# Attention on Trainium2: twelve depthwise taps on VectorE in the dilated stage, four score banks, and a later read

## The chip, the cores and the metric

The kernel runs on all 8 cores of one Trainium2 chip. Two cores share one of four images, and each writes half of its rows; the second gets the image and the filters turned by 180 degrees, so that all cores run the same program. There is no traffic between cores. The metric is the device time in microseconds of the slowest core.

## The reference

Four layers over `x` of shape (4, 96, 56, 56). Only the first, and in it the attention, is touched:

```python
x = x + _dw(x, pos_w, pos_b, 1)                  # 3x3 depthwise
y = _ln(x, n1_w, n1_b)
qkv = _conv1x1(y, qkv_w, qkv_b)
lepe = _dw(qkv[:, 2 * c:], lepe_w, lepe_b, 2)    # 5x5 depthwise on v: 25 taps
q, k, v = (r[0], r[1] * scaling, r[2])           # 3 heads of 32 channels
v = _na(q, k, v, 7, 1)                           # local: each query sees a 7x7 window
v = _na(q, k, v, 9, 6)                           # dilated: a 9x9 window with stride 6
res = v + lepe
x = x + _conv1x1(res, op_w, op_b)
x = x + ffn(_ln(x, n2_w, n2_b))                  # 96 -> 384 -> 96 with gelu
```

Then follow a state-space scan layer, and twice linear attention with a quantised feed-forward layer; they hold some 1,000 of the 1,359 us and stay as they are.

## The kernel before

Channels lie on partitions. `front` (L269 to L358) loads `x` into the padded `XPF`, computes the 3x3 term (five taps on VectorE through `taps_dve`, L259, four on TensorE through diagonal matrices `posD`), the norm, and q, k, v into `Q`, `Kp`, `Vp`. GpSimd has zeroed `Q`, `Kp`, `Vp` and `V1` whole by memsets (L293), since `Kp` and `Vp` have a border of 6 and 4 pixels that the windows read; ScalarE and VectorE wait for these memsets before they write q, k and v.

`attention(which, ...)` runs twice. The local stage (`which == 1`) has T = 28 tiles of 8x14 queries with 280 keys; the dilated stage (`which == 2`) has T = 36 tiles of 100 queries with 100 keys, one for each residue of the stride 6 in rows and columns. The local result goes to `V1`, the dilated one to `RES`.

Each engine runs its own loop over n, and the engines meet in semaphores only. In round n:

- GpSimd copies the queries of tile n+2 (`place`, L489) and the values of tile n+1 (`gather`, L483), and spreads the inverse sums of tile n-1 over 96 columns (`spread_out`, L495).
- TensorE computes `scores(n)`: three masks (L523), then three heads (L525). A head's mask waits until the exponential that read its bank is done (`exped`). Then `turn(n-1)` transposes values (L537) and exponentials (L544); it waits for `r_kept` of tile n-2. Then `turn_r(n-2)` (L553) and `mix(n-2)` (L563), which waits in `read_out` until `read(n-3)` has emptied bank 7. In the dilated stage rounds of the 5x5 convolution follow: 25 - 14 = 11 taps as diagonal matmuls (L574) for each of 7 blocks of 8 image rows, spread over five tiles as 3, 2, 2, 2, 2.
- ScalarE computes the exponentials (L603), and keeps the transposed exponentials (`keep`, L613 or L617) and the transposed inverse sums (`keep_r`, RT, L623). In the dilated stage it keeps first, in the local stage it does the exponentials first.
- VectorE takes the three maxima (`maximum`, L642), with `invert(n-1)` (L656) behind the first; in the local stage it keeps the values (`keep_values`, L649); then come the taps that are due (`tap`, L679, for the first tap of all L675), one tap over 8 image rows (448 columns) each; then `read(n-2)` (L664), which multiplies bank 7 by RT; and in the dilated stage in every fifth round `join` (L687), which adds the convolution's bank to the taps' sum `LED`.

The taps: 7 in the local stage and 7 in the dilated one for each of the 7 blocks, 49 instructions in either. `due(total, n, span)` spreads them over the rounds; in the dilated stage they end 8 tiles before the end. Each tap adds to `LED` in place and waits for the tap before it.

PSUM: in the dilated stage head h's scores are in bank h, bank 3 holds what is transposed, 4 and 5 the convolution, 7 the mix; bank 6 is free.

Of the kernel before, what the change touches and what calls it, by code (L numbers as in the profile page):

```python
# [15 lines left out]
B, C, HW = 4, 96, 56  # L16
NCORES = 8
L = HW * HW

CH = 8 * HW  # L20
NCH = L // CH
# [3 lines left out]
HEADS, HD = 3, 32  # L25
# [9 lines left out]
DT_ROWS = 2 * NS + DR + 1  # L35

POS_PE = (5, 6, 7, 8)
LEPE_FIRST, LEPE_SECOND = 7, 7
LEPE_ROUNDS = 25 - LEPE_FIRST - LEPE_SECOND
LEPE_PE = LEPE_FIRST + LEPE_SECOND  # L40
DWA_PE = tuple(range(4, 9))
# [2 lines left out]
PAD = 6  # L44
PW = HW + 2 * PAD - 2
QW = 60
# [28 lines left out]
def hybrid_kernel(nc, x, packed, ffn_packed, masks1, masks2, out):  # L75
# [16 lines left out]
    with top:  # L92
# [176 lines left out]
        def front(X, Q, Kp, Vp, V1, Q3, Kp3, Vp3, masks, SQ, XM, XP):  # L269
            with ExitStack() as tmp:  # L270
# [14 lines left out]
                @block.gpsimd  # L285
                def _(pool):
                    pool.memset(XP[:, :], 0.0).then_inc(ready, 1)
                    pool.wait_ge(loaded, 16)
                    for tap in POS_PE:
                        pool.tensor_scalar(posD[:, tap, :], w("ident", 0, 96)[0:96, :], w("pos_w", tap, tap + 1), None,  # L290
                                           ALU.mult).then_inc(ready, 1)
                    for t in (Q, Kp, Vp, V1):
                        pool.memset(t[:, :], 0.0).then_inc(ready, 1)  # L293

                @block.tensor
                def _(pe):
# [80 lines left out]
        def at_least(eng, s, n):  # L377

            if n > 0:
                eng.wait_ge(s, n)  # L380

        def attention(which, Q, Kp, Vp, V1, RES, mask, LED, DG):
# [3 lines left out]
            T = NI * NJ  # L386
# [24 lines left out]

            def score(n, h):

                return PS[0:NQ, h, 0:NK]

            def turned(h, k, piece):

# [6 lines left out]
            with ExitStack() as tmp:  # L424
# [17 lines left out]
                def due(total, n, span=T):  # L442

                    return range(total * n // span, total * (n + 1) // span) if n < span else range(0)

                taps, first_tap, ahead = (LEPE_FIRST, 0, 0) if which == 1 else (LEPE_SECOND, LEPE_FIRST, 8)

                TILES_A_ROW = 5

# [4 lines left out]
                    return range(LEPE_ROUNDS * i + lo, LEPE_ROUNDS * i + hi) if i < NCH else range(0)  # L454

                def tapped_rows(i, tap):
                    return image_rows(Vp3, i, tap)

                def image_rows(t3, i, tap):
                    r, q = 8 * i + PAD - 2 + tap // 5, PAD - 2 + tap % 5  # L460
                    return t3[:, r:r + 8, q:q + HW]

                def row_block(t, i):
                    return t[:, 8 * HW * i:8 * HW * (i + 1)].rearrange("c (h w) -> c h w", w=HW)

                if which == 1:
                    @block.sync
# [48 lines left out]
                def _(pe):  # L516
                    pe.wait_ge(masks_in[which], 16)

                    def scores(n):
                        pe.wait_ge(placed, n + 1)  # L520
                        for h in range(HEADS):
                            at_least(pe, exped, 3 * (n - 1) + h + 1)
                            pe.matmul(score(n, h), identb[0:NQ, 0:NQ], mask[:, n * NK:(n + 1) * NK], start=True, stop=False)  # L523
                        for h in range(HEADS):
                            pe.matmul(score(n, h), QC[n % 3][head(h), :], window(Kp3, Kp, 1, n)[head(h)], start=False,  # L525
                                      stop=True).then_inc(scored, 1)
# [110 lines left out]
                @block.vector  # L637
                def _(dve):
                    def maximum(n, h):
                        at_least(dve, exped, 3 * (n - 3) + h + 1)  # L640
                        dve.wait_ge(scored, 3 * n + h + 1)
                        dve.tensor_reduce(nmx[:, n % 3, h:h + 1], score(n, h), AXX, ALU.max, negate=True).then_inc(maxed, 1)  # L642

                    def keep_values(n):
                        dve.wait_ge(v_turned, n + 1)

                        at_least(dve, mixed, n - 1)
                        for k, n0, n1 in PIECES:
                            ins = dve.tensor_copy(VT[n % 2][0:k, n0:n1, :].rearrange("p n c -> p (n c)"),  # L649
                                                  PS[0:k, 3, 96 * n0:96 * n1])  # L650
                        ins.then_inc(v_kept, 1)

                    def invert(n):
                        dve.wait_ge(exped, 3 * n + 3)
                        at_least(dve, spread, n - 1)
                        dve.reciprocal(rinv[:, n % 2, :], rsum[:, n % 3, :]).then_inc(inverted, 1)  # L656

                    def read(n):

                        dve.wait_ge(r_kept, n + 1)  # L660
                        dve.wait_ge(mixed, n + 1)
                        i, j = divmod(n, NJ)
                        o = V13[:, 8 * i:8 * i + 8, 14 * j:14 * j + 14] if which == 1 else grid(RES, 0, n)
                        dve.tensor_tensor(o, PS[0:96, 7, 0:NQ].rearrange("c (h w) -> c h w", w=14 if which == 1 else 10),  # L664
                                          RT[n % 2][:, :].rearrange("c (h w) -> c h w", w=14 if which == 1 else 10), ALU.mult)\
                            .then_inc(read_out, 1)

                    def tap(u):

                        i, t = divmod(u, taps)  # L670
                        o = row_block(LED, i)
                        v, at_tap = tapped_rows(i, first_tap + t), first_tap + t
                        scale = w("lepe_w", at_tap, at_tap + 1)
                        if at_tap == 0:
                            ins = dve.tensor_scalar(o, v, scale, None, ALU.mult)  # L675
                        else:
                            if t:
                                dve.wait_ge(tapped, u)
                            ins = dve.scalar_tensor_tensor(out=o, in0=v, scalar=scale, in1=o, op0=ALU.mult, op1=ALU.add)  # L679
                        ins.then_inc(tapped, 1)  # L680

                    def join(i):

                        o = LED[:, 8 * HW * i:8 * HW * (i + 1)]
                        dve.wait_ge(convolved, i + 1)
                        dve.wait_ge(tapped, taps * (i + 1))
                        dve.tensor_tensor(o, PS[0:96, 4 + i % 2, 0:CH], o, ALU.add).then_inc(joined, 1)  # L687

                    for n in range(T + 2):
                        if n < T:  # L690
                            for h in range(HEADS):
                                maximum(n, h)
                                if h == 0 and n >= 1:
                                    invert(n - 1)
                        elif n == T:
                            invert(n - 1)
                        if which == 1 and 0 <= n - 1 < T:
                            keep_values(n - 1)
                        for u in due(NCH * taps, n, T - ahead):
                            tap(u)  # L700
                        if n >= 2:
                            read(n - 2)
                        if which == 2 and n % TILES_A_ROW == TILES_A_ROW - 1:
                            join(n // TILES_A_ROW)


        def l0_tail(X, Q, Kp, Vp, V1, RES3, LE):
# [1077 lines left out]
```

## Time and profile before

| | |
|---|---|
| median of 3 runs | 1369.38 us (1364.91 to 1392.62) |
| the profiled execution | 1360.5 us |
| its span, slowest core (core 3) | 1358.7 us |
| spans of the eight cores | 1341.3 to 1358.7 us |
| mean granted TensorE clock | 0.959 (core 3), 0.966 to 0.972 on the others |
| front, local stage, dilated stage on core 3 | 0 to 68, 69 to 174, 178 to 301 us |

A row of the timeline gives start and length in us, engine, line, operation, output and inputs, shape, and a count where several like instructions in a row are merged; in brackets stands how long the engine sat idle before, and who ended it. A row of the windows gives, after the length of the stretch, the busy us and the number of instructions of each engine, then the granted clock (1.00 is 2.4 GHz, 0.50 is 1.2 GHz) and the DMA share. An fp32 matmul of the kernel is two instructions in the trace. All rows are of core 3.

### The profile page before, as it was taken

The page shows a single profiled execution, that of the slowest core. Times are in us where ns is not written, and L with a number is a line of the kernel's source. Part 1 is how long each engine was busy: PE and PEld are TensorE (multiplying, and loading weights), DVE is VectorE, ACT ScalarE, POOL GpSimd, SP SyncE. Part 2 cuts the span into 40 slices and gives each one's busy share as a digit, 9 for nine tenths or more (in the row PEclk, how much of TensorE's full clock was granted, in tenths as well). Part 3 has the DMA queues.
Part 4 walks back from the last instruction along what each step waited for, and adds up shares of the span by engine and source line. Part 5 has one row for each costly group of instructions (what it writes and reads, how often), then busy time and mean ns, then how long its engine had stood idle before and what let it go on. Part 6 is the DMA issues. An engine that isn't in the chain of part 4 may idle for free. (4 is left out here: it accounts for less than half of the span.)

```text
span 1358.7 us, 48460 instructions; the slowest of 8 cores (1341.3 to 1358.7 us)
## 1 busy us (share of the span) xinstructions
PE 1238.5 (91%) x20796; PEld 893.0 (66%) x20796; DVE 1079.6 (79%) x1582; ACT 817.1 (60%) x1980; POOL 795.0 (59%) x597
## 2 busy tenths in 40 slices
PE   6999999999788999999999888999898999999886
PEld 3366655544345878888878877888887887633442
DVE  8578856644394989999999899999999999727565
ACT  0567744447235757757767566677677676355474
POOL 5032233310203979889899898999999999600000
PEclk9989999989797999999999999999999999999886
DMA  7076000000106645646555545555555554100000
GB/s 196 0 180 155 3 1 1 1 1 0 36 24 142 145 111 136 142 113 154 123 137 124 134 121 136 139 136 142 132 141 128 142 143 108 38 0 1 1 0 18
DMA packets 27421, 121.76 MB, mean 90 GB/s; under 512 B 5748, under 2 KB 12516, under 8 KB 26776
## 3 DMA queue, kind: packets, MB, share of 16 engines
q1 hardware_dynamic: 27208, 118.66, 36.5%
q8 instruction: 165, 2.70, 0.9%
q14 instruction: 48, 0.39, 0.1%
HBM read 104.19 MB, written 13.65 MB: 87 GB/s over the span
## 5 line engine op out<-in xcount | busy, mean ns | idle before, releaser
L1371 DVE TENSOR_TENSOR_SCAN H<-A,PS 128x454 f32<-128x454 f32 x672 | 678.3, 1077 | 26.5 <-PE PS L1115 24.7
L1305 POOL TENSOR_TENSOR H<-H,CR 128x896 f32<-128x896 f32 x336 | 646.0, 1946 | 64.9 <-DVE H L1371 60.5
L1115 PE MATMUL PS<-DGB,DUT 56*64 56x112 f32 x10752 | 614.4, 260 | 41.6 <-issue 24.5
L1115 PEld LDWEIGHTS PS<-DGB,DUT 56*64 56x64 f32 x10752 | 548.8, 131 | 103.8 <-issue 89.3
L1127 PE MATMUL PS<-H,WP 64*64 64x224 f32 x5376 | 598.3, 363 | 9.6 <-issue 9.2
L1242 ACT ACTIVATE A<-DL,Aneg 128x448 f32<-128x448 f32 x672 | 384.3, 658 | 0.7 <-DVE H L1371 0.2
L1127 PEld LDWEIGHTS PS<-H,WP 64*64 64x64 f32 x5376 | 300.5, 132 | 14.1 <-issue 10.9
L1250 ACT ACTIVATE A<-H 128x4 f32<-128x4 f32 x168 | 33.7, 203 | 126.1 <-DVE H L1371 126.0
L679 DVE SCALAR_TENSOR_TENSOR LED<-Vp,WP,LED 96x448 f32<-96x448 f32 x91 | 68.5, 753 | 1.5
L574 PE MATMUL PS<-Vp,DG 96*96 96x448 f32 x154 | 66.7, 558 | 0.0
L1239 ACT ACTIVATE A<-hc 128x12 f32<-128x12 f32 x48 | 10.8, 226 | 86.7 <-DVE H L1371 61.8
L603 ACT ACTIVATE Pr<-PS,nmx 112x280 f32<-112x280 f32 x84 | 40.5, 491 | 27.4 <-DVE rinv L656 21.6
L642 DVE TENSOR_REDUCE nmx_again<-PS 100x1 f32<-100x100 f32 x108 | 23.8, 248 | 40.9 <-PE PS L525 39.8
L1296 POOL TENSOR_TENSOR DU<-DL,U 128x448 f32<-128x448 f32 x42 | 48.2, 1148 | 13.3 <-DVE DL L1342 13.3
L617 ACT ACTIVATE PVT_again<-PS 100x396 f32<-100x396 f32 x36 | 18.0, 501 | 62.2 <-PE PS L544 60.7
L495 POOL COPY RB_again<-rinv_again 100x96 f32<-100x96 f32 x36 | 9.5, 264 | 78.2 <-DVE rinv_again L656 78.2
L1105 PE MATMUL PS<-WP,DU 64*64 64x64 f32 x1344 | 50.4, 225 | 4.1 <-issue 3.3
L1105 PEld LDWEIGHTS PS<-WP,DU 64*64 64x64 f32 x1344 | 47.7, 141 | 7.6 <-issue 6.3
L213 ACT ACT_TABLE_LOAD x9 | 11.5, 1283 | 62.4 <-PEq L1471 29.8
L1092 PE MATMUL PS<-XD,WP 64*64 64x448 f32 x168 | 45.1, 551 | 1.3 <-DVE DL L1342 1.0
L495 POOL COPY RB<-rinv 112x96 f32<-112x96 f32 x28 | 7.4, 264 | 64.3 <-DVE rinv L656 64.3
L642 DVE TENSOR_REDUCE nmx<-PS 112x1 f32<-112x280 f32 x84 | 34.0, 433 | 13.2 <-PE PS L525 12.8
(285 smaller groups left out, 1712.3 us busy)
## 6 DMA issues: line engine op xcount, KB each, us to landing
CR<-c_rows SPq DMA_DIRECT2D x112, 448.0 KB, 5.1
DGB<-b_diagonals SPq DMA_DIRECT2D x112, 392.0 KB
b_diagonals<-zeros SPq DMA_DIRECT2D x7, 1568.0 KB
M<-in_masks_dram SPq DMA_DIRECT2D x1, 1715.0 KB, 17.8
WP<-in_packed_dram SPq DMA_DIRECT2D x1, 1562.0 KB, 17.5
XPF<-in_x_dram SPq DMA_DIRECT2D x1, 1176.0 KB, 11.2
xg_save<-XG SPq DMA_DIRECT2D x1, 1176.0 KB, 6.3
XG_again<-xg_save SPq DMA_DIRECT2D x1, 1176.0 KB, 7.3
```

The costliest lines, as they stand in the source:

```text
L574: ins = pe.matmul(PS[0:C, 4 + i % 2, 0:CH], DG[:, t, :], image_rows(Vp3, i, LEPE_PE + t), start=(t == 0), stop=(t == LEPE_ROUNDS - 1))
L603: nc.scalar.activation(Pr[n % 2][:, h, :], score(n, h), ACT.Exp, bias=nmx[:, n % 3, h:h + 1], accum_out=rsum[:, n % 3, h:h + 1]).then_inc( ...
L642: dve.tensor_reduce(nmx[:, n % 3, h:h + 1], score(n, h), AXX, ALU.max, negate=True).then_inc(maxed, 1)
L679: ins = dve.scalar_tensor_tensor(out=o, in0=v, scalar=scale, in1=o, op0=ALU.mult, op1=ALU.add)
L1092: ins = pe.matmul(PS[side(h), D_BANK[k], 0:SW], WP[0:64, wd + 64 * h:wd + 64 * h + 64], XD[0:64, SW * c:SW * (c + 1)], start=True, stop=True)
L1105: ins = pe.matmul(PS[side(h), T_BANK[k], 64 * i:64 * i + 64], DU[side(h), q % 2, TB * i:TB * i + 64], w("ident", 64 * h, 64 * h + 64)[side ...
L1115: ins = pe.matmul(b_pair(n, pair, side(h))[:, :, FIRST + TB * i:FIRST + TB * i + TB], DUT[r, KS * (z % 2) + k, at_t, :], DG[r, n // GROUP ...
L1127: ins = pe.matmul(PS[side(1 - h), Y_BANK[k], HT * half:HT * half + HT], w("ident", 64 * h, 64 * h + 64)[side(h), :], H[side(h), m % GROUP, ...
L1242: ins = nc.scalar.activation(A[:, :, k, j, FIRST:FIRST + HT], DL[:, KS * (z % 2) + k, :].rearrange("p (h n) -> p h n", h=2), ACT.Exp, scal ...
L1296: pool.tensor_tensor(DU[:, q % 2, 0:SW][:, flip], DL[:, KS * (z % 2) + k, :][:, flip], pixels(U, z, k), ALU.mult)\
L1305: pool.tensor_tensor(h, h, CR[:, g % N_ROWS, :, HT * half:HT * half + HT], ALU.mult).then_inc(c_up, 1)
L1371: dve.tensor_tensor_scan(h[:, s], a[:, s], flat[:, base(n, pair):base(n, pair) + 2 * SEG], 0.0, ALU.mult, ALU.add).then_inc(scanned, 1)
```

## The change

- `LEPE_SECOND` goes from 7 to 12: in the dilated stage VectorE does 12 taps and TensorE 25 - 19 = 6 for each block, as rounds 2, 1, 1, 1, 1 over five tiles.
- A VectorE tap now covers 16 image rows (896 columns), the last of four such blocks 8 rows. The local stage has 4 x 7 = 28 taps, one in each round. The dilated stage has 4 x 12 = 48, which end 4 tiles before the end (`ahead`), so alternately one and two in a round for 32 rounds.
- In the dilated stage the scores rotate over the banks 0, 1, 2 and 6; a mask waits for the exponential four heads back instead of three.
- In both stages VectorE reads tile n-3 between the second and the third maximum of tile n, where it read tile n-2 at the end of round n. The last three reads stand in the rounds T and T+1.
- `join(i)` stands in round 5i + 8 (at the latest T + 1) instead of 5i + 4.
- The memsets cover only the borders of `Q`, `V1`, `Kp` and `Vp`: 12 small ones instead of 4 whole ones.

```diff
-LEPE_FIRST, LEPE_SECOND = 7, 7
+LEPE_FIRST, LEPE_SECOND = 7, 12
+PAIRS = (NCH + 1) // 2
...
-                    for t in (Q, Kp, Vp, V1):
-                        pool.memset(t[:, :], 0.0).then_inc(ready, 1)
+                    for t in (Q, V1):
+                        t3 = t[:, :].rearrange("c (h w) -> c h w", w=QW)
+                        pool.memset(t3[:, HW:QW, :], 0.0)
+                        pool.memset(t3[:, 0:HW, HW:QW], 0.0).then_inc(ready, 1)
+                    for t3 in (Kp3, Vp3):
+                        pool.memset(t3[:, 0:PAD, :], 0.0)
+                        pool.memset(t3[:, PAD + HW:PW, :], 0.0)
+                        pool.memset(t3[:, PAD:PAD + HW, 0:PAD], 0.0)
+                        pool.memset(t3[:, PAD:PAD + HW, PAD + HW:PW], 0.0).then_inc(ready, 1)
...
-                return PS[0:NQ, h, 0:NK]
+                return PS[0:NQ, h if which == 1 else (0, 1, 2, 6)[(HEADS * n + h) % 4], 0:NK]
...
-                taps, first_tap, ahead = (LEPE_FIRST, 0, 0) if which == 1 else (LEPE_SECOND, LEPE_FIRST, 8)
+                taps, first_tap, ahead = (LEPE_FIRST, 0, 0) if which == 1 else (LEPE_SECOND, LEPE_FIRST, 4)
...
-                    return image_rows(Vp3, i, tap)
+                    r, q = 16 * i + PAD - 2 + tap // 5, PAD - 2 + tap % 5
+                    return Vp3[:, r:r + min(16, HW - 16 * i), q:q + HW]
...
-                    return t[:, 8 * HW * i:8 * HW * (i + 1)].rearrange("c (h w) -> c h w", w=HW)
+                    return t[:, 16 * HW * i:min(16 * HW * (i + 1), L)].rearrange("c (h w) -> c h w", w=HW)
...
-                            at_least(pe, exped, 3 * (n - 1) + h + 1)
+                            at_least(pe, exped, HEADS * n + h + 1 - (HEADS if which == 1 else 4))
...
-                        dve.wait_ge(tapped, taps * (i + 1))
+                        dve.wait_ge(tapped, taps * (i // 2 + 1))
...
+                                if h == 1 and n >= 3:
+                                    read(n - 3)
...
-                        for u in due(NCH * taps, n, T - ahead):
+                        for u in due(PAIRS * taps, n, T - ahead):
                             tap(u)
-                        if n >= 2:
-                            read(n - 2)
-                        if which == 2 and n % TILES_A_ROW == TILES_A_ROW - 1:
-                            join(n // TILES_A_ROW)
+                        if n >= T:
+                            for m in range(n - 3, n - 2) if n == T else (T - 2, T - 1):
+                                read(m)
+                        for i in range(NCH if which == 2 else 0):
+                            if n == min(TILES_A_ROW * i + 8, T + 1):
+                                join(i)
```

## Rows read from the trace of the kernel before

**Rows 1.** The page's first line.
```profile
span 1358.7 us, 48460 instructions; the slowest of 8 cores (1341.3 to 1358.7 us)
```

**Rows 2.** Windows: 23 periods of the local stage, 35 of the dilated stage.
```profile
85.75:165.26 79.51, 76.20 (x923) 53.30 (x921) 67.53 (x202) 60.73 (x210) 20.67 (x66) 1.00 0.45 103
178.13:294.96 116.83, 116.83 (x837) 61.28 (x836) 71.60 (x228) 55.59 (x277) 40.69 (x101) 1.00 0.01 1
```

**Rows 3.** Timeline of a tile of the local stage.
```profile
96.66 0.77 PE L525 MATMUL PS<-Kp,QC 32*112 32x280 f32 x6
...
97.52 0.45 DVE L642 TENSOR_REDUCE nmx<-PS 112x1 f32<-112x280 f32 x1
...
98.08 0.50 ACT L603 ACTIVATE Pr<-PS,nmx 112x280 f32<-112x280 f32 x1 [0.79 <-DVE rinv L656]
...
98.86 0.78 PE L563 MATMUL PS<-PVT 100*32 100x112 f32 x18
...
100.44 0.27 ACT L623 ACTIVATE RT<-PS 96x112 f32<-96x112 f32 x1
100.75 0.27 DVE L664 TENSOR_TENSOR V<-PS,RT 96x112 f32<-96x112 f32 x1 [0.22 <-ACT RT L623]
100.94 0.43 DVE L642 TENSOR_REDUCE nmx<-PS 112x1 f32<-112x280 f32 x1
...
100.97 0.42 PE L537 MATMUL PS<-WP,VR 96*100 96x96 f32 x3
...
103.49 1.10 PE L525 MATMUL PS<-Kp,QC 32*112 32x280 f32 x6
```

**Rows 4.** Timeline of two tiles of the dilated stage.
```profile
231.57 0.59 PE L525 MATMUL PS<-Kp,QC_again 32*100 32x100 f32 x6
...
232.26 0.26 DVE L642 TENSOR_REDUCE nmx_again<-PS 100x1 f32<-100x100 f32 x1 [1.56 <-PE PS L525]
...
232.52 0.40 DVE L642 TENSOR_REDUCE nmx_again<-PS 100x1 f32<-100x100 f32 x2
...
232.66 0.37 PE L563 MATMUL PS<-PVT_again 100*32 100x100 f32 x6
...
232.96 1.76 PE L574 MATMUL PS<-Vp,DG 96*96 96x448 f32 x4
...
234.79 0.59 PE L525 MATMUL PS<-Kp,QC_again 32*100 32x100 f32 x6
...
236.06 1.59 DVE L679 SCALAR_TENSOR_TENSOR LED<-Vp,WP,LED 96x448 f32<-96x448 f32 x2
...
236.40 0.75 POOL L483 COPY VR_again<-V 96x100 f32<-96x100 f32 x1
...
237.43 0.21 ACT L603 ACTIVATION_READ_ACCUMULATOR Pr_again<-PS,nmx_again 100x1 f32 x1
```

**Rows 5.** Timeline of the dilated stage: a tile with three rounds.
```profile
245.83 2.51 PE L574 MATMUL PS<-Vp,DG 96*96 96x448 f32 x6
```

**Rows 6.** Timeline of VectorE at the end of the 3x3 term.
```profile
39.49 1.61 DVE L351 SCALAR_TENSOR_TENSOR X<-PS,WP,X 96x1344 f32<-96x1344 f32 x1 [2.59 <-PE PS L202]
```

**Rows 7.** VectorE's lines by form: busy us, mean ns, idle; front, then dilated stage.
```profile
L259 DVE SCALAR_TENSOR_TENSOR X<-XPF,WP,X 96x1792 f32<-96x1792 f32 x4 | 8.3, 2076 | 0.1
L259 DVE SCALAR_TENSOR_TENSOR X<-XPF,WP,X 96x1344 f32<-96x1344 f32 x4 | 6.4, 1607 | 0.0
...
L679 DVE SCALAR_TENSOR_TENSOR LED<-Vp,WP,LED 96x448 f32<-96x448 f32 x49 | 38.0, 776 | 0.7
L664 DVE TENSOR_TENSOR M<-PS,RT_again 96x100 f32<-96x100 f32 x36 | 11.8, 327 | 6.2 <-ACT RT_again L623 5.4 <-PE PS L563 0.8
L687 DVE TENSOR_TENSOR LED<-PS,LED 96x448 f32<-96x448 f32 x7 | 4.3, 621 | 3.9 <-PE PS L574 3.6
```

**Rows 8.** Windows: six us early in the local stage, and the dilated stage's end.
```profile
74.00:80.00 6.00, 6.00 (x33) 4.57 (x31) 4.30 (x13) 3.44 (x11) 2.15 (x5) 0.50 0.82 203
...
296.00:299.00 3.00, 2.33 (x19) 0.96 (x17) 0.82 (x4) 2.08 (x10) 0.53 (x2) 0.80 0.00 0
```

## The prediction, made before the changed kernel was run

> **What bounds the kernel now.** I read the page first, then the windows, then the timeline of one tile in each attention stage. The page shows a span of 1358.7 us [rows 1], and the edits touch only its first 301 us: the front, the local attention stage (28 tiles) and the dilated one (36 tiles). The windows give their steady parts [rows 2]: 79.51 us for 23 local tiles (3.46 us each), 116.83 us from the first score matmul of the dilated stage to that of its last tile (35 periods, 3.34 us each). In the second window TensorE is busy all the time, in the first 76.20 of 79.51 us. So at most a part of some 200 us in 1359 can move.
>
> *A local tile* [rows 3]. Scores of one tile start at 96.66 us, its first maximum at 97.52 (0.86 later), the exponentials at 98.08 (0.56 later), and ScalarE's last piece of that round, the kept RT, ends at 100.71 (2.63 later). Two things wait for RT: VectorE's read (100.75), behind which the next maximum stands (100.94), and TensorE's L537 (100.97), since `turn` waits for `r_kept`. The loop through the read costs 2.63 + 0.04 + 0.19 + 0.56 = 3.42 us a tile. The loop through TensorE takes two tiles: 0.86 + 0.56 + 2.63 + 0.26 (RT to L537) + 2.52 (L537 to the scores at 103.49) = 6.83 us, 3.415 a tile. The two are equal.
>
> *A dilated tile* [rows 4]. Scores start at 231.57 and again at 234.79: 3.22 us with two convolution rounds. TensorE runs on from the mix (232.66) through the rounds to the next scores, 2.13 us. A third round adds 2.51 - 1.76 = 0.75 us [rows 4, 5]. ScalarE is close behind: in the next tile the last exponential's accumulator read ends at 237.64, 2.85 after the scores at 234.79, and the third head's mask may then follow. With about 0.2 for the semaphore and that mask, this loop would bind at 3.05 without any rounds. So cutting rounds alone is worth 0.17 us a tile; the fourth bank is what lets more out.
>
> **The change part by part.**
>
> *Memsets of borders only.* They free GpSimd and perhaps VectorE in the first 21 us. VectorE ends its taps ahead of TensorE anyway: it idles 2.59 us before the last L351 until TensorE's wave is over [rows 6]. I cost it at 0, both ends; were TensorE not in front, 2 to 4 us would be to gain.
>
> *Local stage.* 28 taps of mostly 896 columns replace 49 of 448. From 1792 and 1344 columns (2.076 and 1.607 us [rows 7]) a tap costs 0.469 us per 448, so 1.14 us at 896 and 0.67 at 448: one tap of 1.14 instead of mostly two of 0.67. VectorE is not the bound here. The read of tile n-3 moves between the second and the third maximum. That removes the read's loop, but the TensorE loop stays at 3.415. Behind the moved read stand the third maximum (0.19 later, nearly what it has of slack before the third exponential) and the mix, which waits for the read: it would end at 0.86 + 1.06 = 1.92 us after the scores, and the mix starts at 2.20 (98.86 [rows 3]), so it is covered by 0.28 us. I take 0. Below: if L537 came right behind the scores (they last 0.77 us, and 3.415 - 2.52 puts L537 0.89 behind their start), 0.12 us a tile, 3 us in all; above: 0.02 a tile.
>
> *Dilated stage, TensorE.* 77 rounds become 42. A block of five tiles has rounds 2,1,1,1,1 instead of 3,2,2,2,2. Each tile loses one, 0.75 us.
>
> *Fourth bank.* The third head's mask now waits for the second exponential of the tile before, 0.32 us earlier: ScalarE's loop goes from 3.05 to 2.73 us.
>
> *The read's new place, a new wait.* `mix(n-2)` needs `read(n-3)`. Before, that read was done in the previous VectorE round; now it follows this tile's second maximum. From the scores: first maximum at 0.69, second 0.26 later (the x2 row), the read 0.15 behind that, 0.33 long [rows 4, 7], so it ends at 1.43; with 0.07 for the semaphore the mix starts at 1.50, where it started at 1.09. TensorE then goes on for 2.13 - 0.75 = 1.38 us. A tile of one round costs 2.88, with two rounds 3.63.
>
> *VectorE in the dilated stage.* 48 taps over 32 tiles, alternately one (even tiles) and two (odd); the last 12 are of 448 columns. From first maximum to first maximum: 0.58 us for the maxima (the pair is over at 232.92, less the 0.08 by which an instruction starts before the one ahead ends, as the read and the maximum in [rows 3]), 0.25 for the read, so 0.83 up to the tap, the tap 1.14, and 0.2 for GpSimd's copies: two taps took 1.59 us where the slope gives 1.34 [rows 4]; less 0.08 overlap. One tap: 2.1 us, under TensorE's. Two taps: 0.83 + 2.28 + 0.25 - 0.08 = 3.28, above it. Seven joins add 0.54 each [rows 7]; only those in odd tiles (13, 23) are on the path.
>
> The Trainium skill (SBUF — State Buffer, Who interferes with whom) says that a VectorE instruction with two SBUF inputs contends with a GpSimd instruction that reads SBUF, and the one that comes first keeps the port for its whole length. The trace agrees in kind: GpSimd's copy took 0.75 us beside the taps and ended inside them [rows 4]. By that rule a copy can be held for a full tap of twice the length, and the sum still stands while it has its tile's time; where it hasn't is the third case below.
>
> *Sum of the 35 periods.* Tile 0, with nothing to turn or mix yet: taken as 2.4, a tile of 3.2 less a round. Tile 1 (two taps, no read yet) 3.0. Tile 2, no wait on the read, 2.7. Six tiles of two rounds (5, 10, .. 30) at 3.63: 21.8. Seventeen of one round at 2.88: 49.0. Seven odd ones at 3.28: 23.0. Two odd ones with a join, 3.82: 7.6. Together 109.5 against 116.83: 7.3 us less. At the end `join(6)` now stands behind the last read: +0.55. Net **6.8 us less**.
>
> The profiled execution took 1360.5 us for its span of 1358.7, some 9 us under the median of the three runs, 1369.38 (the lowest is 1364.91). The step goes off both alike: span 1352, and the median **1362 us**.
>
> **Rivals.**
>
> *A, the sum above* (0.55): 1362 us, own range 1357 to 1367.
>
> *B, more comes out* (0.22). The read doesn't bind the mix, because the first maximum comes sooner than 0.69, and the local tiles drop towards TensorE's own time. One-round tiles at 2.73 give 2.5, two-round ones at 3.22 give 2.5, the local stage 3: 8 us more, 1354. For it: TensorE has 0.12 us of slack in each local tile. Against it: the loop through RT is untouched.
>
> *C, VectorE becomes the bound and the kernel gets slower* (0.15). A long tap locked out behind a copy, or a copy behind it: every odd tile then pays. Of the twelve tiles with two taps of 896 columns ten have one round (5 and 15 have two, whose time covers the taps), and each takes the excess of both its taps. Break-even is 0.34 us more per tap, 1.48 instead of 1.14. At twice the 448 row's mean under contention (2 x 0.776 = 1.55 us [rows 7]) the ten tiles cost 8.2 us, and the result is 1.4 us slower, 1371; at 1.7 us, 4.4 slower. Against it: the excess in the trace is 0.25 us for two taps and comes per copy, not per column.
>
> *D, the clock* (0.04). TensorE has gaps now. When work thinned at 296 to 299 us the granted clock fell to a mean of 0.80 [rows 8], and at 1.2 GHz (0.50) it got through 33 matmuls in 6 us [rows 8], against 11.6 a us in the steady local stage [rows 2], less than half. A dilated tile would then take about 5 us instead of 3: four such tiles take back the gain, all of them put it at 1430. Against it: the local stage kept 1.00 with 4% idle, and the new tiles leave about 17%.
>
> *E, nothing moves* (0.04): another wait holds each tile at 3.2 to 3.3, 1369 us.
>
> **How the numbers follow.** The likeliest is A, 1362. C and D end slower, B faster. 1350 to 1373 takes in A, B, C's row and E, and leaves out D and the tails, under 2 in 10 with the scatter of some 4 us between executions. A difference under 2% (27 us) can hardly be told from none here: faster by more would need a dilated stage at two thirds of its time, 0.01; slower by more only D in most tiles, 0.03; within 2%, 0.96.
>
> **What the profile after would show.** Right: local tiles still 3.4 us apart, L537 still waiting for RT; dilated tiles alternately 2.9 and 3.3 us, 3.6 every fifth; L563 waiting for the read L664; taps of 1.1 to 1.4 us; the last score matmul some 109 us after the first; clock 1.00. Wrong: local tiles under 3.3, dilated ones under 2.8 (B); odd ones above 4 with GpSimd's copies stretched (C); clock under 1.00 in the stage (D).

## The result: 1388 us, slower, because the TensorE clock fell in the dilated stage

The changed kernel takes 1388.22 us (median of 5, 1384.9 to 1395.21) where the kernel before takes 1366.3 us beside it (median of 5). The ratio is 1.016, with a 95% interval from 1.0134 to 1.0187: some 22 us slower, where 1362 us, slightly faster, was forecast. In some executions cores take some 20 us longer behind the scan, at a lower granted clock there (in the profiles of the kernels below with two fillers, the burst, eleven rounds, nine rounds, the split alone and the late read alone, 198 to 205 us instead of 178 to 186), and the ratios leave out only part of these executions, so a total is read together with the time of the stage itself.

The page of the changed kernel (the last two rows: line, engine, operation, shape, count | busy us, mean ns | idle us):

```profile
span 1386.2 us, 48305 instructions; the slowest of 8 cores (1370.5 to 1386.2 us)
PE 1253.6 (90%) x20726; PEld 905.3 (65%) x20726; DVE 1075.6 (78%) x1560; ACT 819.4 (59%) x1980; POOL 797.4 (58%) x605
PEclk9989985557987999999999999999999999999987
L688 DVE SCALAR_TENSOR_TENSOR LED<-Vp,WP,LED 96x896 f32<-96x896 f32 (+1 forms) x72 | 75.2, 1045 | 0.6
L583 PE MATMUL PS<-Vp,DG 96*96 96x448 f32 x84 | 65.8, 897 | 0.0
```

The seventh to ninth of the 40 slices (208 to 312 us) have the digit 5 in the clock's line: half of full speed, in the dilated stage. The convolution matmuls went from 154 to 84 as meant, and their busy time is still 65.8 us, since one now lasts 897 ns in the mean. The dilated stage as a whole, in windows of core 1, the slowest: the first row goes from the first score mask to that of the last tile (the second of [rows 2] begins and ends at the score matmuls behind the masks, which makes 0.2 us); the other rows are six-microsecond pieces of it.

```profile
177.52:318.12 140.60, 138.09 (x767) 74.19 (x766) 79.41 (x225) 55.61 (x277) 52.28 (x101) 0.58 0.00 1
192.00:198.00 6.00, 5.37 (x46) 2.91 (x44) 4.99 (x13) 3.22 (x16) 3.46 (x6) 1.00 0.00 0
198.00:204.00 6.00, 5.37 (x41) 2.81 (x42) 5.37 (x14) 3.21 (x16) 3.46 (x6) 0.88 0.01 4
204.00:210.00 6.00, 6.00 (x35) 3.45 (x34) 3.47 (x11) 1.61 (x8) 1.72 (x3) 0.50 0.00 0
300.00:306.00 6.00, 6.00 (x27) 2.84 (x26) 2.13 (x7) 1.62 (x9) 1.26 (x3) 0.50 0.00 0
```

The stage took 140.60 us for 35 periods where 116.83 [rows 2] had been. The granted clock is 1.00 (2.4 GHz) up to about 202 us, 0.50 (1.2 GHz) from 204, and it is still 0.50 a hundred microseconds later, although TensorE is now busy for 6.00 of 6.00 us. VectorE is at 2.13 to 3.47 us of 6: it is not the bound.

The same core's timeline, before the fall and after it:

```profile
188.24 0.30 PE L532 MATMUL PS<-mask,identb 100*100 100x100 bf16 x3
...
190.07 1.17 DVE L688 SCALAR_TENSOR_TENSOR LED<-Vp,WP,LED 96x896 f32<-96x896 f32 x1
190.11 0.37 PE L572 MATMUL PS<-PVT_again 100*32 100x100 f32 x6 [0.48 <-DVE M L673]
...
190.23 1.23 POOL L492 COPY VR_again<-V 96x100 f32<-96x100 f32 x1
...
190.41 0.99 PE L583 MATMUL PS<-Vp,DG 96*96 96x448 f32 x2
...
191.24 0.30 PE L532 MATMUL PS<-mask,identb 100*100 100x100 bf16 x3
...
192.57 0.32 DVE L673 TENSOR_TENSOR M<-PS,RT_again 96x100 f32<-96x100 f32 x1
...
192.91 2.35 DVE L688 SCALAR_TENSOR_TENSOR LED<-Vp,WP,LED 96x896 f32<-96x896 f32 x2
192.94 0.37 PE L572 MATMUL PS<-PVT_again 100*32 100x100 f32 x6 [0.32 <-DVE M L673]
...
194.82 0.30 PE L532 MATMUL PS<-mask,identb 100*100 100x100 bf16 x3
...
197.68 0.30 PE L532 MATMUL PS<-mask,identb 100*100 100x100 bf16 x3
...
202.41 0.50 PE L572 MATMUL PS<-PVT_again 100*32 100x100 f32 x6 [0.32 <-DVE M L673]
202.84 1.81 PE L583 MATMUL PS<-Vp,DG 96*96 96x448 f32 x2
...
204.45 0.46 PE L532 MATMUL PS<-mask,identb 100*100 100x100 bf16 x3
...
208.52 0.46 PE L532 MATMUL PS<-mask,identb 100*100 100x100 bf16 x3
```

From mask to mask: 3.00 us (188.24 to 191.24), then 3.58 for the tile with two rounds (191.24 to 194.82) and 2.86 (194.82 to 197.68). After the fall a one-round tile takes 4.07 (204.45 to 208.52) and the same two convolution instructions 1.81 us instead of 0.99. In each tile at full clock the mix (L572) waits 0.3 to 0.5 us for the moved read: the new wait that the prediction costed at 0.41.

Core 7 fell at 196.5 us, in the same tile 8 as core 1; the other six fell later, in tile 14 or at the start of tile 15. On core 0 the timeline shows what stood just before:

```profile
210.12 0.37 PE L572 MATMUL PS<-PVT_again 100*32 100x100 f32 x6 [0.49 <-DVE M L673]
...
213.28 0.37 PE L572 MATMUL PS<-PVT_again 100*32 100x100 f32 x6 [0.64 <-DVE M L673]
...
215.49 0.61 DVE L696 TENSOR_TENSOR LED<-PS,LED 96x448 f32<-96x448 f32 x1
...
216.80 0.37 PE L572 MATMUL PS<-PVT_again 100*32 100x100 f32 x6 [0.98 <-DVE M L673]
...
218.55 0.46 PE L532 MATMUL PS<-mask,identb 100*100 100x100 bf16 x3
```

and its windows of three microseconds give the clock around it:

```profile
214.00:217.00 3.00, 2.02 (x22) 1.14 (x20) 2.97 (x9) 1.43 (x9) 1.19 (x4) 1.00 0.02 5
217.00:220.00 3.00, 3.00 (x20) 1.63 (x15) 1.22 (x4) 0.51 (x4) 1.15 (x1) 0.55 0.00 0
```

The `join` of round 13 stands behind two taps, so the next tile's read is late, the mix of tile 14 waits 0.98 us, and the clock falls behind it.

Summed by core in the profiled executions (from the first to the last exponential of each attention stage, and of the scan):

| | before | after |
|---|---|---|
| local stage, 8 cores | 94.2 to 97.1 us | 93.2 to 97.1 us |
| dilated stage | 118.3 | six cores 134.2 to 135.1; cores 1 and 7 142.5 |
| from there to the scan's start | 128.9 to 132.0 | 129.7 to 131.2 |
| scan | 740.4 to 747.5 | 749.3 to 757.6 |
| behind it | 179.5 to 186.2 | 177.8 to 184.8 |

The dilated stage costs 16 to 24 us, and the slowest core (1) is one with 24. Against the slowest core of the kernel before (3) it also has 9 us more in the scan and 6 less behind it, 27.5 us between the two spans; the ratio, over all executions, says 22. The scan, whose code is unchanged, was also longer in this execution; over all kernels run here it took 736 to 763 us with no relation to the edits or to the clock of the dilated stage (745 to 763 in the fastest kernel below), so I count it as scatter between executions, and its cause stays open.

### The profile page after: what moved, and what is told of

It reads as the page before. It is cut to its first block and busy times, and to the rows that moved or that the text cites. A ratio compares the mean times of both kernels' runs of the same rounds, so it can differ in the third digit from the quotient of the medians.

```text
span 1386.2 us, 48305 instructions; the slowest of 8 cores (1370.5 to 1386.2 us)
## 1 busy us (share of the span) xinstructions
PE 1253.6 (90%) x20726; PEld 905.3 (65%) x20726; DVE 1075.6 (78%) x1560; ACT 819.4 (59%) x1980; POOL 797.4 (58%) x605
## 5 line engine op out<-in xcount | busy, mean ns | idle before, releaser
L1140 PEld LDWEIGHTS PS<-H,WP 64*64 64x64 f32 x5376 | 311.4, 132 | 28.6 <-issue 25.2
L1263 ACT ACTIVATE A<-H 128x4 f32<-128x4 f32 x168 | 33.8, 204 | 129.7 <-DVE H L1384 129.7
L688 DVE SCALAR_TENSOR_TENSOR LED<-Vp,WP,LED 96x896 f32<-96x896 f32 (+1 forms) x72 | 75.2, 1045 | 0.6
L583 PE MATMUL PS<-Vp,DG 96*96 96x448 f32 x84 | 65.8, 897 | 0.0
L1252 ACT ACTIVATE A<-hc 128x12 f32<-128x12 f32 x48 | 10.8, 225 | 85.9 <-DVE H L1384 65.6
```

The source lines that it names most:

```text
L583: ins = pe.matmul(PS[0:C, 4 + i % 2, 0:CH], DG[:, t, :], image_rows(Vp3, i, LEPE_PE + t), start=(t == 0), stop=(t == LEPE_ROUNDS - 1))
L1140: ins = pe.matmul(PS[side(1 - h), Y_BANK[k], HT * half:HT * half + HT], w("ident", 64 * h, 64 * h + 64)[side(h), :], H[side(h), m % GROUP, ...
```

## The experiments

The theory after reading the traces: TensorE's new waits, short as they are, let its clock fall, and all of the loss is that (D of the prediction). Its rival: the tiles are slow for another reason (the taps, the read, the banks), and the clock is a companion. The summary, with the dilated stage from first to last exponential (before: 118.3):

| kernel | us (range, runs) | ratio to before, interval | dilated stage, us | clock there |
|---|---|---|---|---|
| changed | 1388.22 (1384.9 to 1395.21, 5) | 1.016, 1.0134 to 1.0187 | 134.2 to 142.5 | falls, all cores |
| + two fillers a tile | 1367.92 (1351.38 to 1370.42, 8) | 0.9915, 0.9854 to 0.9977 | 107.6 to 107.7 | 1.00 |
| + one filler a tile | 1364.66 (1348.44 to 1414.03, 10) | 0.9912, 0.9859 to 0.9964 | 107.4 to 107.5 | 1.00 |
| + two thin fillers | 1378.66 (1) | | 136.2 to 137.1 | falls, all cores |
| + one filler in tiles 0 to 15 | 1369.77 (1) | | 121.7 to 128.9 | falls later |
| + a burst in tile 20 | 1398.03 (1394.28 to 1401.78, 2) | | 137.8 to 145.6 | rises, falls again |
| joins in even rounds | 1389.88 (1376.39 to 1419.25, 6) | | 106.4 to 140.2 | two cores 1.00 |
| eleven rounds again (7 taps on VectorE) | 1394.16 (1388.41 to 1396.78, 4) | | 130.5 to 130.6 | 1.00 |
| nine rounds (9 taps on VectorE) | 1372.22 (1361.34 to 1393.84, 10) | 0.9935, 0.9881 to 0.999 | seven 120.2 to 120.3, one 138.7 | one core falls |
| dilated read back early | 1352.09 (1344.58 to 1364.45, 4) | 0.9879, 0.9805 to 0.9952 | 100.5 to 101.2 | 1.00 |
| before + split only | 1406.5 (1387.97 to 1443.11, 5) | 1.0125, 1.0036 to 1.0214 | 143.6 to 149.6 | falls, all cores |
| before + banks only | 1366.68 (1361.2 to 1395.52, 10) | 0.9966, 0.9932 to 1.0001 | 118.0 | 1.00 |
| before + late read only | 1397.37 (1) | | 130.9 to 131.1 | 1.00 |

The totals of different rows can't be set against each other: the kernel before, run beside them, had medians of 1366.3 us (changed), 1380.53 (two fillers, eleven and nine rounds, split), 1367.59 (one filler, thin fillers, early read, banks) and 1370.72 (even joins), and a single execution of 1413.56 beside the fillers up to tile 15, the burst and the late read. Where a kernel was run once or no ratio was to be had, the reading is of the stage by core, not of the total.

### Does the clock carry the loss? Filler matmuls

Matmuls whose result is overwritten by the next tile's mask go into the stretch in which TensorE waits for the read; nothing of the computation changes.

```diff
                             turn_r(n - 2)
+                            if which == 2 and n + 1 < T:
+                                for _ in range(2):     # 1 in the kernel with one filler
+                                    pe.matmul(PS[0:NQ, (0, 1, 2, 6)[(HEADS * n + 3) % 4], 0:448],
+                                              identb[0:NQ, 0:NQ], warm[0:NQ, 0:448], start=True, stop=True)
                             mix(n - 2)
```

Two of them:

> The changed kernel with two more matmuls in each dilated tile, between turn_r(n-2) and mix(n-2): bf16, 100 x 100 weights, 448 columns of the constant tile, into the score bank of the next tile's first head, where the mask overwrites them. They add 0.37 us of TensorE work where L572 waits 0.32 to 0.48 us for the read. Clock theory (the loss is the fall to 1.2 GHz in the dilated stage, because TensorE's work got thin): the clock stays at 1.00 in the stage, tiles 2.9 to 3.3 us apart, first to last score matmul 109 us instead of 140.6, and the time 1360 to 1366 us. Wait theory (the new read wait and the long taps are the loss, the clock only follows): the added work comes on top, 1388 us or more.

One, and, as a control of the placing, two of 16 columns instead of 448:

> The changed kernel with one filler matmul of 448 columns in each dilated tile (0.19 us of work) instead of two. Clock theory with a dose: either half is enough, then 107 us for the stage on all cores and 1355 us as with two; or it lies between, then some cores fall late in the stage, 107 to 130 us by core, and the time, that of the slowest core, is 1370 to 1385 us.

> The control of the filler: the changed kernel with the same two matmuls in each dilated tile, but of 16 columns instead of 448, so that the instructions are there and the work isn't. Clock theory: work is what counts, so the granted clock falls to 0.50 within the stage as in the changed kernel (134 to 143 us for the stage, 1385 us and more). If it were the instructions' mere presence or a shift in time that kept the clock with the filler, it stays at 1.00 here and the stage takes 107 us.

Timeline of core 1 with one filler of 448 columns:

```profile
190.84 0.30 PE L532 MATMUL PS<-mask,identb 100*100 100x100 bf16 x3
...
192.06 0.35 PE L599 MATMUL PS<-warm,identb 100*100 100x448 bf16 x1
...
192.54 0.37 PE L572 MATMUL PS<-PVT_again 100*32 100x100 f32 x6
...
193.67 0.50 PE L532 MATMUL PS<-mask,identb 100*100 100x100 bf16 x3
```

Timeline of core 0 with two thin ones:

```profile
188.84 0.22 PE L599 MATMUL PS<-warm,identb 100*100 100x16 bf16 x2
189.49 0.37 PE L572 MATMUL PS<-PVT_again 100*32 100x100 f32 x6 [0.43 <-DVE M L677]
```

The next two rows are six us of core 1 at or right behind tile 14, the first with one filler, the second with two thin ones:

```profile
214.10:220.10 6.00, 5.25 (x42) 2.74 (x42) 4.82 (x13) 2.94 (x16) 3.46 (x6) 1.00 0.00 0
216.00:222.00 6.00, 6.00 (x33) 3.43 (x34) 3.06 (x7) 1.61 (x8) 1.91 (x4) 0.53 0.00 0
```

The mix still starts when the read is done (a tile of 2.83 us, 190.84 to 193.67, as without the filler), so the filler shortens nothing; it only fills most of the wait, of which 0.12 us is left. With it all eight cores keep 1.00 and the stage takes 107.5 us instead of 134 to 143. With the thin ones, which change the instruction stream in the same place, the clock falls as in the changed kernel and the stage takes 136 to 137. The clock is the cause of the loss: one filler of 448 columns held it, two of 16 in the same place did not. Even with the filler the mixes of tiles 14 and 24 waited 0.78 and 0.82 us behind a join, and the clock held: a single wait of that length isn't enough by itself. The whole kernel with one filler is faster than the kernel before (0.9912).

Two more kernels move the filler in time. One filler in the tiles 0 to 15 only (`if which == 2 and n < 16`):

> The changed kernel with one filler matmul (448 columns) a tile in the first 16 dilated tiles only. If the clock goes by the work TensorE has at the time, it holds through these tiles on all cores, past tiles 9 and 14 where it fell in the changed kernel, and falls some tiles after the filler ends, so the stage takes 120 to 132 us. If only the start of the stage decides, it holds to the end: 107 us.

Forty in tile 20 (`if which == 2 and n == 20`, a range of 40):

> The changed kernel with 40 filler matmuls in a row in tile 20, when the clock has been at 1.2 GHz for some tiles: 15 us of dense work at that clock, less once it rises. If dense work is what the chip waits for, the clock rises within the burst and the tiles after it take 2.8 to 3.6 us instead of 4.07 and 5.57; the stage then takes about 134 us plus the burst of 8 to 12 us, less 1.2 us for each tile until it falls again. If it stays down whatever the work, the burst costs its 15 us and the stage takes 150 us.

With fillers up to tile 15 every core passed the tiles 8 and 14, in or right behind which the changed kernel had fallen, at 1.00. Two cores fell at 232 and 237 us, six at 248 to 258, on core 0 behind a mix that had waited 1.02 us after the join of round 23. The windows of core 0 with the burst:

```profile
234.00:240.00 6.00, 6.00 (x35) 3.75 (x36) 4.42 (x13) 1.97 (x9) 2.67 (x6) 0.50 0.01 3
240.00:246.00 6.00, 6.00 (x24) 3.59 (x22) 0.57 (x1) 1.25 (x8) 0.78 (x1) 0.70 0.00 0
246.00:252.00 6.00, 6.00 (x39) 3.40 (x38) 0.09 (x1) 0.00 (x0) 0.00 (x0) 1.00 0.00 0
258.00:264.00 6.00, 4.68 (x43) 2.38 (x41) 4.73 (x14) 3.21 (x16) 3.00 (x6) 1.00 0.01 1
264.00:270.00 6.00, 6.00 (x30) 3.24 (x28) 2.46 (x10) 1.61 (x8) 1.26 (x3) 0.51 0.00 0
```

The level of 0.50 is no property of the late tiles: dense work brings 1.00 back, the next tiles run at 2.85 to 3.53 us, and at 264 us, behind a wait of 1.01 us, the clock falls again. The burst makes its own tile 13.5 us long where 5.57 stood, so it gains nothing.

### Which part of the change opens the door? One part at a time

Before with the split alone (`LEPE_SECOND = 12` in the kernel before), with the four banks alone (the first diff, and a mask that waits for the exponential four heads back), and with the late read alone in the dilated stage (the second; its last three reads stand behind the last tile):

```diff
-                return PS[0:NQ, h, 0:NK]
+                return PS[0:NQ, h if which == 1 else (0, 1, 2, 6)[(HEADS * n + h) % 4], 0:NK]
```

```diff
+                                if which == 2 and h == 1 and n >= 3:
+                                    read(n - 3)
...
-                        if n >= 2:
+                        if which == 1 and n >= 2:
                             read(n - 2)
```

> The kernel before with the split alone: 12 taps on VectorE (single row blocks, three a tile), 6 rounds on TensorE. Three banks and the read at the end of the round stay. Clock theory: TensorE's work thins to about 2.4 us a tile of 3.1, the clock falls to 0.50 somewhere in the stage and the time is 1380 us or more. Wait theory (the loss comes from the read's place and the long taps): clock 1.00, tiles of 3.05 us (ScalarE's loop of three banks), 107 to 110 us for the stage and a time of 1358 us.

> The kernel before with the four score banks alone. TensorE's own work (3.12 to 3.2 us a tile with two rounds) is the bound there, so the tiles stay at 3.2 and 3.97 us, the stage at 117 to 118 us, the clock at 1.00 and the time within 0.3% of before. A gain of 3 us or more would mean that ScalarE's loop, not TensorE, set the 3.2 us.

> The kernel before with the late read alone, in the dilated stage: read of tile n-3 between the second and third maximum of tile n. 11 rounds a block, single row blocks and three banks stay. The mix waits 0.4 us more in each tile, so tiles of 3.61 and 4.36 us and 132 us for the stage at a clock of 1.00, about 1382 us. If the read wait were covered there, 118 us. If the gap alone can bring the clock down with all eleven rounds in place, it falls: above 1400 us.

The split alone, timeline of core 3 while its clock was 1.00 (in this kernel the mask is L523):

```profile
182.47 0.81 PE L523 MATMUL PS<-mask,identb 100*100 100x100 bf16 x3 [0.23 <-ACT Pr_again L603]
...
185.57 0.80 PE L523 MATMUL PS<-mask,identb 100*100 100x100 bf16 x3
...
188.65 0.80 PE L523 MATMUL PS<-mask,identb 100*100 100x100 bf16 x3
```

Tiles 3.08 and 3.10 us long: ScalarE's loop through three banks, which the prediction worked out at 3.05. The three masks take 0.8 us instead of 0.30, since the second and the third come late behind their banks. Here too TensorE has short waits, from another engine, and here too the clock falls, on seven cores within the stage's first eleven microseconds. So the late read isn't needed for the fall; TensorE with less to do and a short wait in each tile was enough. The banks alone move nothing (0.9966), since with eleven rounds TensorE is the bound. The late read alone makes tiles of 3.60 us (4.36 with three rounds) at a clock of 1.00: 12.6 us lost in the stage, by the wait itself.

Now the changed kernel with more rounds, `LEPE_SECOND` at 7 (eleven rounds a block) and at 9:

> The changed kernel with 7 taps on VectorE and 11 on TensorE in the dilated stage, as before the change; taps over two row blocks, four banks, late reads stay. Clock theory: clock 1.00 throughout the stage. The read wait stays in each tile, so a tile of two rounds takes 3.6 us and one of three 4.35, 132 us for the stage's 35 periods, and the time is about 1380 us. If the late read cost nothing, tiles would be 3.2 and 4.0 us and the time 1366 us. If the thin TensorE work is not what lowers the clock (but the gap at the mix is), it falls here too: above 1400 us.

> The changed kernel with 9 taps on VectorE and 9 rounds per block on TensorE in the dilated stage (2,2,2,2,1 over five tiles). Clock theory: 0.6 rounds a tile more than the changed kernel may be enough to hold the clock at 1.00; then tiles of 3.6 us (two rounds behind the read wait) and 2.9 us, 121 us for the 35 periods, and 1370 us. If that is not enough work, the clock falls as in the changed kernel and the time is 1395 us or more. Wait theory: more TensorE work behind the same wait, slower than the changed kernel in any case.

Eleven rounds keep 1.00 with the same wait of 0.31 us before each mix, and the stage takes 130.5 us, as with the late read alone. With nine rounds seven cores kept 1.00 (120.2 us), and core 7 fell at 258 us and took 138.7. The edge lies near here, and on it the cores of one execution differ.

Two windows at a clock of 1.00, the split alone on core 3 before its fall and eleven rounds on core 0:

```profile
183.00:189.00 6.00, 5.87 (x44) 2.90 (x44) 5.63 (x17) 3.06 (x16) 3.84 (x7) 1.00 0.01 3
192.00:198.00 6.00, 5.38 (x46) 2.91 (x45) 3.20 (x12) 2.05 (x10) 2.61 (x6) 1.00 0.01 3
```

The kernel that lost its clock on every core shows TensorE busier (5.87 of 6.00 us) than the one that kept it (5.38). So the busy share of the profile doesn't tell them apart, and the idle share that the prediction argued with could not have done so. What the runs show is which edits bring the fall: six rounds with a wait; with eleven rounds and the same wait, or six without it (below), the clock stays. What the chip itself goes by stays open.

### The single long wait

The changed kernel with the odd joins one round later, where one tap is due:

```diff
-                            if n == min(TILES_A_ROW * i + 8, T + 1):
+                            if n == min(TILES_A_ROW * i + 8 + i % 2, T + 1):
```

> The changed kernel with the joins of the odd rounds 13, 23 and 33 moved into the even rounds 14, 24 and 34, which have one tap only. In the changed kernel the join in round 13 stands behind two taps, so that the next maximum and the read come late, and the mix of tile 14 waits 0.97 to 0.98 us for the read where it waits 0.31 to 0.64 us in the tiles around; on cores 0, 5 and 6 the clock falls within some two us of that wait, and in the kernel with a burst the second fall, at about 264 us, follows a wait of 1.01 us behind the join of round 23. Theory G (the single long wait drops the clock; the short ones alone would not): without it the six cores that fell in tile 14 keep 1.00 beyond 222 us, most of them to the end of the stage, first to last exponential some 107 to 110 us there, and the time comes to about 1365 on the cores that hold; cores 1 and 7, whose fall came in tile 8 or 9 without such a wait, stay open. Theory S (the short wait of every tile suffices, the long one only happened to stand there): the clock falls all the same within a few tiles of the fourteenth on most cores, the stage takes 134 to 143 us and the kernel some 1388.

The cores of this kernel, first to last instruction and mean clock:

```profile
core 0: 1351.6 us, clock 0.961
core 1: 1372.1 us, clock 0.942
core 2: 1347.8 us, clock 0.958
...
core 5: 1372.6 us, clock 0.929
```

Neither theory holds alone. The wait before tile 14's mix fell to some 0.45 us, and none of the seven cores that reached it at 1.00 fell there: without the long wait that fall does not come. But core 5 fell at about 204 us and five cores at 231 to 236, behind waits of 0.3 to 0.6 us only. Cores 0 and 2 kept 1.00 to the end, with stages of 106.4 us. So the long wait set the moment on six cores of the changed kernel, the short waits can bring the fall by themselves, and with them alone it differs from core to core.

### The version without the wait

The changed kernel with the dilated read where it had been; the local stage keeps the late one:

```diff
-                                if h == 1 and n >= 3:
+                                if which == 1 and h == 1 and n >= 3:
                                     read(n - 3)
...
+                        if which == 2 and n >= 2:
+                            read(n - 2)
-                        if n >= T:
+                        if which == 1 and n >= T:
```

> The changed kernel with the read of tile n-2 back at the end of the round in the dilated stage, so that the mix no longer waits for a read of the same round. All else as changed. If the gap before the mix is what thins TensorE's work to the point of falling, it goes from 2.4 us of work in tiles of 2.95 to 2.4 in tiles of some 2.75, the clock stays at 1.00, the stage takes 102 to 106 us and the kernel about 1355. If six rounds a block are too few whatever the gap, as the split alone showed, the clock falls here too: tiles of 4.07 and 5.57 us, and 1385 us or more.

Its timeline on core 1:

```profile
194.45 0.37 PE L572 MATMUL PS<-PVT_again 100*32 100x100 f32 x6
194.60 0.50 ACT L626 ACTIVATE PVT_again<-PS 100x396 f32<-100x396 f32 x1 [1.15 <-PE PS L553]
194.62 2.52 DVE L688 SCALAR_TENSOR_TENSOR LED<-Vp,WP,LED 96x896 f32<-96x896 f32 x2
...
196.33 0.30 PE L532 MATMUL PS<-mask,identb 100*100 100x100 bf16 x3
...
197.65 0.37 PE L572 MATMUL PS<-PVT_again 100*32 100x100 f32 x6
...
198.81 0.59 PE L532 MATMUL PS<-mask,identb 100*100 100x100 bf16 x3
```

Most mixes wait for nothing. Tiles of one round take 2.47 to 3.05 us, many of them 2.73 to 2.79 (here 2.48, 196.33 to 198.81, a tile in which no mask waited), the clock stays at 1.00 on all cores, and the stage takes 100.5 to 101.2 us, 17 less than before. It is the fastest kernel of the study, 1352.09 us, 1.2% faster than the kernel before (ratio 0.9879, 0.9805 to 0.9952). A tile still leaves TensorE short waits (0.18 us at a mix in some tiles, 0.29 more in a row of masks); they did not cost it the clock here.

## Why the prediction was wrong, step by step

**The step that failed** is the clock: the sum of the 35 periods takes 1.00 throughout and puts the fall at nothing, on one argument, rival D's: "Against it: the local stage kept 1.00 with 4% idle, and the new tiles leave about 17%." The periods took 140.60 us on the slowest core where 109.5 were forecast, and 105.99 with the clock held (one filler, core 1, masks at 170.96 and 276.95 us). The sentence weighs the right danger, and yet D got 0.04 and stayed outside the range. Its measure did not carry either: the new tiles left TensorE idle for 10% (5.37 busy of 6.00 us at 192 us), no more than the tiles of eleven rounds that kept 1.00. The local stage said nothing of tiles with several times its idle share, and no row of the kernel before showed 1.00 held with as much; the one thinner stretch in the trace had fallen [rows 8]. The chance should have been open, and the range should have reached D. The added wait and the removed rounds were each costed as time on TensorE's path only, and not as what they do to the clock. The forecast "within 2%, 0.96" came true at 1.016, by luck: on six cores the stage lost some 27 us to the clock and had gained 11.

**D's price was too high.** "A dilated tile would then take about 5 us instead of 3: four such tiles take back the gain, all of them put it at 1430." At 0.50 it took 4.07 us with one round and 5.57 with two, against 2.86 and 3.58. The 33 matmuls in 6 us [rows 8] were of the local kind, and the cold tile has no waits left, since TensorE is then slower than the read. So a cold tile costs 1.2 us (2.0 with two rounds), and the 20 periods from tile 15 on cost about 16 x 1.14 + 4 x 2.0 = 26 us (1.14 is 4.07 less the mean of 2.83 and 3.03, tiles of one and of two taps): the 134.2 to 135.1 us of six cores less the 107.5 with the clock held are 27.

**The sum of A came within 3.5 us, for the clock it assumed.** With one filler, which holds 1.00 and moves no tile, the stage took 107.5 us against 118.3: 10.8 less, where 7.3 were forecast. One-round tiles 2.83 to 2.86 (forecast 2.88), two rounds 3.58 (3.63). The term that was too big is the pair of taps: "Two taps: 0.83 + 2.28 + 0.25 - 0.08 = 3.28"; such a tile and the one after it take 5.86 us together (2.83 and 3.03) instead of 6.16, and the first three tiles took 7.5 instead of 8.1. The taps cost 1.17 us for 896 columns and 2.35 a pair (1.14 and 2.28 forecast).

**The read's new wait**, "it ends at 1.43; with 0.07 for the semaphore the mix starts at 1.50": shown. In the tile whose mask starts at 191.24 the scores start at 191.47, the read ends at 192.57 + 0.32 = 192.89, 1.42 behind them, and the mix starts at 192.94, 1.47 behind them. Its waits of 0.31 to 0.50 us stand for the 0.41. The late read alone cost 12.6 us.

**B, more comes out, "The read doesn't bind the mix"**: not so. From the fourth tile on the mix waited for it in every tile at full clock, and the one-round tiles took 2.83 to 3.05 us and not 2.73. With the clock held by one filler the ratio of 0.9912 does come to 1354 us, B's number, but through the cheaper pairs of taps.

**Fourth bank**, "from 3.05 to 2.73 us": shown from both sides. Three banks bind at 3.08 to 3.10 (split alone), four at 2.73 to 2.79 (early read), where a tile without a late mask took 2.48. Alone it is worth nothing, since it only lets out what the rounds leave.

**C, VectorE or the shared port as the bound**: not so. GpSimd's copy beside a long tap took 1.23 us (190.23) where 0.75 stood in [rows 4], and nobody waited for it. The Trainium skill (SBUF — State Buffer, Who interferes with whom) says that the instruction that comes first keeps the port for its whole length; the trace agrees for GpSimd's copy, which started 0.16 us behind a tap and ended at 191.46, 0.22 behind that tap's end (190.07 + 1.17 = 191.24); the tap's own excess over the forecast was 0.03 us.

**Local stage and memsets at 0**: the stage took 93.2 to 97.1 us against 94.2 to 97.1 (the median core 0.5 less), and its start did not move (69.4 to 71.1 us against 68.9 to 71.1).

## What to carry to other kernels

When an edit takes matmul work from TensorE and puts a wait into its loop, cost it at both clock levels: read from the trace what the stretch takes at 0.50, and ask which rows show the clock held with work as thin and waits as frequent as the new ones; if none do, the fall is an open case with a real chance. When work leaves TensorE, try to remove the waits in the same edit (here the order of one read decided between 1388 and 1352 us), and look at the granted clock by core and slice before any other view. Where a wait can't be removed, a matmul of no use in it can hold the clock, and here that was worth 27 us of the stage on six cores and 35 on the slowest.

## What the runs showed of the hardware that I had not expected

- With six rounds a block, waits of 0.3 to 0.5 us in tiles of 2.8 to 3.6 were enough for the granted clock to go from 1.00 to 0.50 on two cores, and a single one of 1.0 stood before the fall of the six others; TensorE was never idle for longer. With eleven rounds a block the same waits of 0.31 us left it at 1.00. The Trainium skill (TensorE: Matmul & The Clock Gate, Part 1) says that half rate is the default and activity releases it; the two levels in the dilated stages and the release by the burst agree with the trace. The table in that part of the Trainium skill lets the half rate return after an idle stretch, and no core had a long one here. The Trainium skill (TensorE: Matmul & The Clock Gate, A second HAM failure mode: psum-queue depth-cycling) tells of a kernel whose clock swings because TensorE idles briefly but often between groups of matmuls; the falls here, with waits of 0.3 to 1.0 us while instructions kept coming, agree with that.
- The low level kept itself: at 0.50 the same tiles fill TensorE's time, 6.00 of 6.00 us, and still it stayed for a hundred microseconds, while forty dense matmuls brought 1.00 back.
- At the edge the fall differs from core to core, and no run shows why. In one execution of one kernel cores fell in tile 10, in tile 19 or 20, or never (106.4 to 140.2 us for the stage), and the slowest of eight cores sets the time.
